# Graph layer kernel: the FFNs work on units of four node tiles, with 500-column up projections, one gelu for each, and the down projection's partial sums right behind it

**Trace summary.** One profiled execution on the slowest core, in us unless ns is written; L12 is line 12 of the kernel. 1 busy time (PEld: TensorE's weight loads), 2 busy tenths in 40 slices (PEclk: granted clock), 3 DMA queues, 4 the chain that ended last, 5 costly groups with the idle time before them and its releaser, 6 DMA issues. The chain is left out here.

```text
span 1826.5 us, 26244 instructions
## 1 busy us (share of the span) xinstructions
PE 1586.9 (87%) x8971; PEld 1300.4 (71%) x8971; DVE 1251.6 (69%) x2790; ACT 1044.7 (57%) x2782; POOL 1174.5 (64%) x882
## 2 busy tenths in 40 slices
PE   5989578999976799997956999978657999589999
PEld 3445368999744699995546999945557999478998
DVE  6337776877787678666976877679746865578623
ACT  2647436666664376665724776666336777259633
POOL 3418876878888768788887778888845877240000
PEclk9989888999997899998988999989878999799999
DMA  7666565556765655568557555685794555320002
GB/s 170 192 176 165 155 153 146 147 151 173 190 169 158 172 130 156 154 175 200 145 148 166 148 159 160 168 202 156 176 195 131 155 152 167 89 53 1 1 1 71
DMA packets 206237, 263.79 MB, mean 144 GB/s; under 512 B 119412, under 2 KB 151918, under 8 KB 206106
## 3 DMA queue, kind: packets, MB, share of 16 engines
q0 software_dynamic: 148128, 164.73, 36.7%
q1 hardware_dynamic: 56370, 95.84, 18.7%
q10 hardware_dynamic: 1608, 1.56, 0.3%
HBM read 190.42 MB, written 70.70 MB: 143 GB/s over the span
## 5 line engine op out<-in xcount | busy, mean ns | idle before, releaser
L519 POOL DMA_INDIRECT KV<-kv_tab,src_i x400 | 550.9, 1377 | 158.2 <-issue 120.0
L512 POOL DMA_INDIRECT QWB<-q_tab,dst_i x400 | 549.3, 1373 | 155.4 <-issue 117.3
L1346 PE MATMUL bank<-hT,w_big 128*128 128x125 f32 x4000 | 476.3, 278 | 0.0
L1346 PEld LDWEIGHTS bank<-hT,w_big 128*128 128x128 f32 x4000 | 466.3, 195 | 0.3
L1355 PE MATMUL bank<-w_down,hg 128*125 128x256 f32 x2000 | 454.1, 380 | 0.0
L1355 PEld LDWEIGHTS bank<-w_down,hg 128*125 128x125 f32 x2000 | 367.2, 188 | 50.8
L1101 ACT ACTIVATE hg<-bank,b_mix 128x125 f32<-128x125 f32 x800 | 226.2, 372 | 69.7 <-PE bank L1346 69.0
L1402 PE MATMUL bank<-w_qkv,hT 128*125 128x512 f32 x400 | 199.5, 623 | 0.0
L1090 ACT ACTIVATE hT<-bank,ln 128x125 f32<-128x125 f32 x200 | 90.1, 451 | 144.9 <-PE bank L1330 140.3
L710 DVE TENSOR_TENSOR QWB<-QWB,KV 125x1280 f32<-125x1280 f32 x80 | 118.8, 1485 | 76.1 <-DMA KV<-kv_tab,src_i 75.0
L754 DVE SCALAR_TENSOR_TENSOR S<-S,same 125x264 f32<-125x264 f32 x320 | 158.7, 496 | 11.3
(11 more groups left out here) (244 smaller groups left out, 2173.1 us busy)
## 6 DMA issues: line engine op xcount, KB each, us to landing
log<-S SPq DMA_DIRECT2D x80, 595.0 KB
QWB<-q_tab,dst_i POOLq DMA_INDIRECT x400, 4.6
KV<-kv_tab,src_i POOLq DMA_INDIRECT x400, 5.4
kv_tab<-kvs SPq DMA_DIRECT2D x5, 1137.5 KB
log<-S SPq DMA_DIRECT2D x80, 69.1 KB
w_big<-in_L_mix_W SPq DMA_DIRECT2D x4, 1024.0 KB, 10.1
w_down<-in_L_mix_W SPq DMA_DIRECT2D x4, 1024.0 KB, 19.2
xm<-in_x SPq DMA_DIRECT2D x5, 560.0 KB
```

Of the source, the lines that this page charges most:

```text
L512: gp.indirect_dma_start(out=Q[:, b % 2, t, :], out_offset=None, in_=q_tab, in_offset=bass.IndirectOffsetOnAxis(ap=dst_i[:, b * T + t:b * T ...
L519: gp.indirect_dma_start(out=KV[:, b % 2, t, :], out_offset=None, in_=kv_tab, in_offset=bass.IndirectOffsetOnAxis(ap=src_i[:, b * T + t:b * ...
L1346: ins = mm(psH(i, half)[:, k, :], w_big[:, c, (4 * half + k) * 128:(4 * half + k + 1) * 128], columns_in[:, c, :], start=(c == 0), stop=(c ...
```

**Timings so far.**

- median of 3 runs: 1830.39 us (1826.36 to 1831.15)
- profiled execution, its own time: 1828.56 us
- its span: 1826.5 us, mean granted clock 0.937
- TensorE matmuls (PE): 1586.9 us, 87%
- TensorE weight loads (PEld): 1300.4 us, 71%
- VectorE (DVE): 1251.6 us, 69%
- GpSimd (POOL): 1174.5 us, 64%
- ScalarE (ACT): 1044.7 us, 57%

**Reference program.**

```python
def _layernorm(x, g, b):
    mu = x.mean(-1, keepdims=True)
    var = ((x - mu) ** 2).mean(-1, keepdims=True)
    return (x - mu) * jax.lax.rsqrt(var + EPS) * g + b
def gnn(x):                                        # HEADS = 8, D = 32, E = 50000, n = 3125
    q, k, v = (x @ W + b for each of q, k, v)      # [n, 8, 32]
    logits = einsum('ehd,ehd->eh', q[dst], k[src]) / sqrt(D)
    attn = softmax of logits over the edges of one dst
    agg = segment_sum(attn[:, :, None] * v[src], dst)
    y = x + gelu(agg + (x @ Wskip + bskip))
    return layernorm(y) * gamma + beta
def mix(x):                                        # DEPTH = 4
    for i in range(DEPTH):
        h = _layernorm(x, ln1_g[i], ln1_b[i])
        x = x + _linear_attn(h, Wq[i], Wk[i], Wv[i], Wo[i], bo[i])
        h = _layernorm(x, ln2_g[i], ln2_b[i])
        x = x + (gelu(h @ W1[i] + b1[i]) @ W2[i] + b2[i])      # W1 256x1024, W2 1024x256
    return x
def ffn(x):                                        # one sequence of 3125 rows
    weights = x @ wr + br
    sel = the k - 1 = 1561 rows with the largest weights
    y = gelu_tanh(sel @ w1 + b1) @ w2 + b2
    return x with y * weight added at the selected rows
xn = layernorm(x)
x = x + gnn(xn) + mix(xn)
x = x + ffn(layernorm(x))
```

**Change tried.** The 25 tiles are split into units of 1, 4, 4, 4, 4, 4, 4 (in the last FFN the final unit is split into 3 and 1). For each 128-row chunk of the hidden layer a unit has two up matmuls over all its columns, up to 500, into one PSUM bank, and one gelu. The chunk's share of the down projection follows two chunks later, and sums for all tiles of the unit stay open in two PSUM banks until the eighth chunk; the next unit uses two others. The transposes of the next unit, the attention ahead (now 11 tiles) and the edge work are spread over the chunks. VectorE adds the FFN's result of tile i - 4 instead of i - 1 at step i, and the last four after the loop. The normalised rows have a ring of three tiles instead of five. Lines of the diff that only follow from this are left out.

```diff
@@ -39,11 +39,14 @@
 PARTS = (0, 32, 64)
-AHEAD = 10
+AHEAD = 11
 EARLY = 3
+RING = 3
+UNITS = ((0,),) + tuple(tuple(range(i, i + 4)) for i in range(1, NT, 4))
+LAST_UNITS = UNITS[:-1] + (UNITS[-1][:-1], UNITS[-1][-1:])
 
 CHUNKS = (2, 3, 5, 5, 5, 3, 2)
-OUT_PARTS = ((0, 5), (5, 10), (10, 15), (15, 20), (20, 23), (23, 25))
+OUT_PARTS = ((0, 5), (5, 10), (10, 15), (15, 20), (20, 24), (24, 25))
 SUMS_FROM = 16
...
@@ -167,12 +181,12 @@
 
-        xh = sb("xh", [P, G, HID])
+        xh = sb("xh", [P, RING, HID])
         dst_x = xh[:, :, :].rearrange("p j f -> p (j f)")[:, 0:EPP + 1]
         dst_f = dst_x[:, 1:EPP + 1]
         ends = sb("ends", [P, 2])
-        hT = sb("hT", [128, 4, C, P])
-        hg = sb("hg", [128, 2, KC, P])
+        hT = sb("hT", [128, C, 9, P])
+        hg = sb("hg", [128, 3, 4, P])
         hg_flat = hg[0:P, :, :, :].rearrange("p a k n -> p (a k n)")
...
@@ -289,11 +303,26 @@
 
-        def psY(i):
-            return bank[6 + i % 2][0:P, 0:HID]
-
-        def psH(i, half):
-            return bank[2 + 2 * (i % 2) + half][:, 0:4 * P].rearrange("p (k n) -> p k n", k=4)
+        def psY(units, i):
+
+            u, j = place_in(units, i)
+            return bank[(6, 4)[u % 2] + j // 2][0:P, j % 2 * HID:(j % 2 + 1) * HID]
+
+        def psH(n, width):
+            return bank[2 + n % 2][:, 0:width * P].rearrange("p (j n) -> p j n", j=width)
+
+        def columns_of(key):
+
+            if key[0] == "q":
+                return hT[:, :, key[2] % 4 if key[2] < AHEAD else 8, :]
+            if key[0] in ("f", "r"):
+                u, j = place_in(UNITS if key[0] == "f" else LAST_UNITS, key[-1])
+                return hT[:, :, 4 * (u % 2) + j, :]
+            return hT[:, :, key[-1] % 4, :]
+
+        def step(L, u, k):
+
+            return (L * len(UNITS) + u) * KC + k
 
...
@@ -860,10 +889,10 @@
                 def fed(i):
-                    v.wait_ge(y_done, L * NT + i + 1)
+                    v.wait_ge(y_done, L * NT + bank_full(UNITS, i))
                     if L + 1 == LAYERS:
                         v.wait_ge(x_added, i + 1)
-                    nc.vector.tensor_tensor(xm[:, i, :], psY(i), xm[:, i, :], ALU.add).then_inc(y_free, 1)
+                    nc.vector.tensor_tensor(xm[:, i, :], psY(UNITS, i), xm[:, i, :], ALU.add).then_inc(y_free, 1)
 
...
@@ -893,19 +922,21 @@
                             attended_stats(i + AHEAD)
-                        if i:
-                            fed(i - 1)
+                        if i >= 4:
+                            fed(i - 4)
 
                     edges(EDGES["f", L, i], between)
-                    if i:
-                        fed_stats(i - 1)
+                    if i >= 4:
+                        fed_stats(i - 4)
                     for g in range(EARLY, NG):
                         if i == (g - EARLY) * G:
                             shifted_queries(L, g)
                         if i == (g - EARLY) * G + 2:
                             query_sums(L, g)
-                fed(NT - 1)
-                fed_stats(NT - 1)
+                for i in range(NT - 4, NT):
+                    fed(i)
+                for i in range(NT - 4, NT):
+                    fed_stats(i)
             edges(EDGES["end",])
...
@@ -1082,25 +1113,26 @@
             def turned(key, gain=None, shift=None):
-                u = U[key]
-                act.wait_ge(pt_done, u + 1)
+                act.wait_ge(pt_done, U[key] + 1)
+                into = columns_of(key)
                 if gain is None:
-                    nc.scalar.activation(hT[:, u % 4, :, :], psT(key), ACT.Copy).then_inc(hT_ready, 1)
+                    nc.scalar.activation(into, psT(key), ACT.Copy).then_inc(hT_ready, 1)
                 else:
-                    nc.scalar.activation(hT[:, u % 4, 0, :], psT(key)[:, 0, :], ACT.Identity, scale=gain[0], bias=shift[0])
-                    nc.scalar.activation(hT[:, u % 4, 1, :], psT(key)[:, 1, :], ACT.Identity, scale=gain[1], bias=shift[1]).then_inc(hT_ready, 1)
+                    nc.scalar.activation(into[:, 0, :], psT(key)[:, 0, :], ACT.Identity, scale=gain[0], bias=shift[0])
+                    nc.scalar.activation(into[:, 1, :], psT(key)[:, 1, :], ACT.Identity, scale=gain[1], bias=shift[1]).then_inc(hT_ready, 1)
+
+            def last_in_place(i):
+
+                return NT - 1 - (NT - 1 - i) % RING
 
             def normalised(i, rows, s, before):
 
                 act.wait_ge(pt_done, U[before] + 1)
-                nc.scalar.activation(xh[:, i % G, :], rows, ACT.Identity, scale=rstd[:, s, i:i + 1], bias=nmr[:, s, i:i + 1]).then_inc(xh_ready, 1)
-
-            def hidden(h0, i, half, function, bias):
-                act.wait_ge(h_done, h0 + 2 * i + half + 1)
-                for k in range(4):
-                    ins = nc.scalar.activation(hg[:, i % 2, 4 * half + k, :], psH(i, half)[:, k, :], function,
-                                               bias=bias[:, 4 * half + k:4 * half + k + 1])
-                ins.then_inc(hg_ok, 1)
+                nc.scalar.activation(xh[:, i % RING, :], rows, ACT.Identity, scale=rstd[:, s, i:i + 1], bias=nmr[:, s, i:i + 1]).then_inc(xh_ready, 1)
+
+            def hidden(n, width, function, bias):
+                act.wait_ge(h_done, n + 1)
+                nc.scalar.activation(hg[:, n % 3, 0:width, :], psH(n, width), function, bias=bias).then_inc(hg_ok, 1)
 
...
@@ -1168,7 +1200,7 @@
                     act.wait_ge(ln2_ok, L * NG + i // G + 1)
-                    normalised(i, xm[:, i, :], 1, ("f", L, i - G) if i >= G else ("a", L, i + NT - G))
+                    normalised(i, xm[:, i, :], 1, ("f", L, i - RING) if i >= RING else ("a", L, last_in_place(i)))
 
...
@@ -1210,29 +1242,28 @@
                     edge_weights(EDGES["c", L, i])
-                for i in range(4):
-                    f_rows(i)
+                f_rows(0)
+                f_rows(1)
                 turned(("f", L, 0), gain2, shift2)
-                turned(("f", L, 1), gain2, shift2)
-                for half in range(2):
-                    hidden(L * 2 * NT, 0, half, ACT.Gelu, b1_mix[:, L, :])
-                for i in range(NT):
-                    if i + 2 < NT:
-                        turned(("f", L, i + 2), gain2, shift2)
-                    if i + 1 < NT:
-                        hidden(L * 2 * NT, i + 1, 0, ACT.Gelu, b1_mix[:, L, :])
-                    if i + 4 < NT:
-                        f_rows(i + 4)
-                    if i + 1 < NT:
-                        hidden(L * 2 * NT, i + 1, 1, ACT.Gelu, b1_mix[:, L, :])
-                    if i + AHEAD + 1 < NT:
-                        turned(("q", L, i + AHEAD + 1))
-                    for g in range(EARLY, NG):
-                        if i == (g - EARLY) * G + 1:
-                            query_weights(L, g)
-                    edge_weights(EDGES["f", L, i])
-                    if L + 1 == LAYERS and i:
-                        x_rows(i - 1)
+                for u, unit in enumerate(UNITS):
+                    for k in range(KC):
+                        hidden(step(L, u, k), len(unit), ACT.Gelu, b1_mix[:, L, k:k + 1])
+                        if k % 2 == 0:
+                            if u + 1 < len(UNITS):
+                                turned(("f", L, UNITS[u + 1][k // 2]), gain2, shift2)
+                            continue
+                        if unit[-1] + 1 + (k + 1) // 2 < NT:
+                            f_rows(unit[-1] + 1 + (k + 1) // 2)
+                        if k // 2 < len(unit):
+                            i = unit[k // 2]
+                            if i + AHEAD + 1 < NT:
+                                turned(("q", L, i + AHEAD + 1))
+                            for g in range(EARLY, NG):
+                                if i == (g - EARLY) * G + 1:
+                                    query_weights(L, g)
+                            edge_weights(EDGES["f", L, i])
+                            if L + 1 == LAYERS and i:
+                                x_rows(i - 1)
                 if L + 1 == LAYERS:
...
@@ -1283,16 +1314,8 @@
 
-            turned(("r", 0))
-            turned(("r", 1))
-            for half in range(2):
-                hidden(LAYERS * 2 * NT, 0, half, ACT.Gelu_apprx_tanh, b1_ffn)
-            for i in range(NT):
-                if i + 2 < NT:
-                    turned(("r", i + 2))
-                if i + 1 < NT:
-                    hidden(LAYERS * 2 * NT, i + 1, 0, ACT.Gelu_apprx_tanh, b1_ffn)
-                    hidden(LAYERS * 2 * NT, i + 1, 1, ACT.Gelu_apprx_tanh, b1_ffn)
+            def beside(i):
+
                 if i == 0:
...
@@ -1313,8 +1336,17 @@
                     xhat_rows(4 * G, NT)
-                if i:
-                    ffn_rows(i - 1)
+
+            turned(("r", 0))
+            for u, unit in enumerate(LAST_UNITS):
+                for k in range(KC):
+                    hidden(step(LAYERS, u, k), len(unit), ACT.Gelu_apprx_tanh, b1_ffn[:, k:k + 1])
```

(156 more changed lines are left out.)

**Estimate beforehand.** It took TensorE alone as the bound in the last FFN, with GpSimd's gathers nearly full in the mixing FFNs. Terms in us: 4.5 + 2 + 9 - 2 = 13.5, so 1830.4 - 13.5 = 1817 us, range 1800 to 1832.

**Effect.** Run time went up by 5.1%.

The kernel became slower. The median is 1922.47 us (1918.62 to 1929.37, four runs) against 1830.77 us (1826.36 to 1833.70, four runs), a ratio of 1.0507 with a 95% interval of 1.047 to 1.0545. The profiled execution took 1918.62 us, its span is 1916.5 us, 90.0 us more than before.

What follows compares the result with a forecast made beforehand.

Steps and rivals of the forecast that it cites:

- The step that failed: In the four mixing FFNs, ScalarE's fewer gelus were counted as off TensorE's path; gain 9 us, half of 18 us.
- The other side: At 24 units, results four at a time make VectorE and ScalarE late for edge work, 1 us each: 1841 us; slower 0.12.
- The gathers as a bound: In the four mixing FFNs, nearly full GpSimd gathers leave little slack, so only half of 18 us is gained, 9 us.
- The wide matmul: In each FFN, one 500-column up record costs 422 ns instead of 446 for four; 0.75 us saved a unit, 4.5 us an FFN.
- the predicted 6.5: In the last FFN, 4.5 us from wide up records plus 2 us where it starts behind ScalarE.

**Why the prediction was wrong.**

**The main cause.** The attention of a tile some tiles ahead is computed beside each step i of a mixing FFN. The change moved its matmul (tile i + 11) to a point right ahead of where ScalarE takes the edge exponentials of step i. VectorE's program adds that attention before it makes the logits of the same step, and ScalarE's program has the exponentials ahead of the next gelus and transposes. So an attention matmul released about 4.9 us of VectorE work, then as much of ScalarE's (3.4 us to the end of the second table load, then a gelu and the read of a transpose), and only then TensorE's next transpose. TensorE had about 7 us of work meanwhile, two chunks, and stood still for the other 2.97 us in the turn that was traced. It waited 21.3 us for ScalarE in the first mixing FFN, where the kernel before waited for nothing; GpSimd's gathers waited 39.0 us there instead of 10.4. Moving the attention add behind the edge work, one move in VectorE's order with every unit, gelu and table load kept, brought the kernel from 1922.5 to 1830.9 us, 0.9995 times the kernel before. On balance that is the whole loss. The other way round, putting the attention behind the next up projection in the old tile-by-tile kernel made it 39 us slower, 1870.2 us. In the first FFN of that run TensorE waited only 3.1 us, so late edge work has a part in those 39 us that is not told apart from the loop.

**The step that failed.** The prediction counted ScalarE's work as off TensorE's path in the mixing FFNs and gave those FFNs a gain of 9 us. They lost 89.0 us, and in them TensorE stood idle for 106.4 us instead of 21.7. ScalarE's busy time did fall, from 1044.7 to 944.7 us; what mattered was the place of the exponentials in ScalarE's order against the place of the attention in TensorE's. Before, 3.57 us of up projection and more lay between the two; after, nothing but one transpose. The sum had durations in it and no order.

**The other side.** The prediction named lateness of the edge work as the way to be slower, the right place, and priced it at 1 us for each of 24 units, which would have ended at 1841 us. Measured it was 89.0 / 24 = 3.7 us a unit, of which 9.3 us in all are a longer stop at the start of the fourth layer's FFN. It also put the cause at results that come four at a time. The adds of the FFN's results waited 0.4 us in 140 us, so that was not it, and with the attention add moved the kernel was as fast as before with four results at a time.

**The gathers as a bound.** The prediction took GpSimd as nearly full and expected to lose half of the gain to it. In the first mixing FFN of the changed kernel the gathers waited 39.0 us for VectorE, and in its second half they are 63.5% of the chain of waits: they start late and pass the delay on. Their number is not what holds the changed kernel up, for with the attention add moved the same gathers fit into an FFN of 197.9 instead of 225.1 us. The half that they were to take is not seen there either: the first and third FFNs gained 4.3 and 3.8 us of the 4.5 that the wide matmuls were to give each.

**The wide matmul.** Predicted 422 ns for a 500-column record and 0.75 us saved a unit; measured 420 ns and 0.9 us. This term held. Yet with the attention add moved the kernel is level with the one before, not 13.5 us faster. By the spans: the first and third layer's FFNs gained 4.3 and 3.8 us, the second lost 2.4; the fourth lost 7.5, where TensorE stood 30.9 us instead of 21.6 us at its start, with ScalarE waiting for a store of edge sums that is queued behind reloads of the input and skip rows (the first unit, of one tile, left TensorE 6.5 us of work ahead of this stop instead of 18.5); the last FFN and the stretch before it gained 2.0 instead of the predicted 6.5; the stretches between the layers grew by 3.8 in all, the first FFN started 1.2 us earlier, and what follows the last FFN took 0.4 us less. That makes the 2.0 us by which the profiled span was longer than before. Each of these is read from the traces; none was tried by itself.

**The clock.** In the first layer's FFN TensorE stood idle for 225 - 204.3 = 20.7 us, at a mean granted clock of 0.96; with the attention add moved it was busy for 197.4 of 198 us at 0.98. So of the 27 us between the two, some 20 are less idle time and some 7 less busy time. The lower mean clock came with the idle time and went with it.

**ScalarE's order and its tables.** In this trace a load of the exponential's table took 1.28 us, the exponential 0.25 us, and the load back to gelu 1.28 us, with the next gelu 2.86 us after the first load began. The Trainium skill, "ScalarE: Activation LUTs", section "What ACT_TABLE_LOAD costs", gives 1283 ns for the load, which agrees, and about 1380 ns of drain for every switch on top, which does not show here: by an estimate from that section's 2.66 us for a switch, the pair would take 5.3 us. The Trainium skill, "PSUM — Partial Sum Buffer", section "Engine vs sequencer instructions", says that the queues of ScalarE, VectorE and GpSimd are strict FIFO; the trace agrees for ScalarE: a gelu whose matmuls had ended at 341.61 us began at 347.99 us, behind an exponential for whose logits the engine had stood idle for 4.25 us.

**What to carry to other kernels.**

When work is regrouped into larger units, write down for every engine what stands behind what in its program, and add up the loop that the semaphores close through several engines; compare it with the work that each engine still has in hand. A fall in an engine's busy time says nothing about that loop. If a trace shows three engines each waiting for another, move the wait that the following work doesn't need (here an add, put behind the logits) before you add slack further down.

**What was not expected of the hardware.**

Moving VectorE's attention add behind the edge work brought the changed kernel to 1830.9 us. Putting ScalarE's exponentials one chunk later on top of that, which was to add slack, cost 26 us (1857.3 us): VectorE waited 43.7 us for them in a stretch of 300 us instead of 13.3. And an engine's wait can come from a DMA queue: at the start of the fourth layer's FFN TensorE stood still for 30.9 us, and the chain behind it leads to SyncE's queue, which was held for 33.44 us by a reload before it reached a store that ScalarE needed landed.

```profile
1391.14 33.44 SPq L489
...
1424.63 0.71 SPq L468
...
1425.39 12.30 DMA log<-S
...
1437.77 0.22 ACT L L1149
```

This is the chain of waits of the changed kernel at that point: the reload of the skip rows (L489), the store of edge sums (L468), its landing, and ScalarE's first operation behind it.
